# A deformable convolution's tile loads: y positions ahead of the row blocks

**Trace summary.** How to read it: one execution, slowest core, us unless ns; L and a number is a source line. 1 busy time by engine, 2 the same in 40 slices (tenths; PEclk the granted TensorE clock), 3 DMA queues, 4 the chain that set the end, 5 groups by cost and what they waited for, 6 DMA issues and landing times.

```text
span 958.8 us, 24472 instructions
## 1 busy us (share of the span) xinstructions
PE 789.6 (82%) x9542; PEld 480.3 (50%) x9542; DVE 720.8 (75%) x998; ACT 571.2 (60%) x757; POOL 412.4 (43%) x452
## 2 busy tenths in 40 slices
PE   3989789433869970989998999999989899899986
PEld 3533458313329960545555555555555555555453
DVE  4697743204856782898898898898898889889886
ACT  3202143100333342788788788788888888889874
POOL 6200001000010007576766767766676676676630
PEclk9998897857899995999999999999999999999998
DMA  5000040124003469386876877868867868778650
GB/s 224 13 0 1 0 89 23 20 70 44 1 0 105 125 173 300 94 248 181 225 226 184 228 218 202 235 199 206 249 188 211 240 190 211 228 204 224 206 156 13
DMA packets 96882, 142.70 MB, mean 149 GB/s; under 512 B 42672, under 2 KB 80912, under 8 KB 92256
## 3 DMA queue, kind: packets, MB, share of 16 engines
q1 hardware_dynamic: 84096, 114.43, 42.7%
q0 software_dynamic: 12448, 25.35, 10.4%
q10 hardware_dynamic: 288, 2.21, 0.6%
HBM read 108.90 MB, written 14.68 MB: 129 GB/s over the span
## 4 chain that ended last, share of the span: by engine, by line
PE 45%; DMA 17%; DVE 13%; SPq 12%; ACT 6%; issue 6%; ACTq 0%; DVEq 0%
PE PS L1029 42%; DMA regW<-positions 11%; DVE X L764 4%; ACT regL L650 3%; DVE regH L919 2%; SPq L351 2%; SPq L354 2%; SPq L371 2%; DVE regW L967 1%; SPq L372 1%; PE PS L1152 1%; DMA X<-in_x 1%; DVE X L767 1%; DVE stats L768 1%; SPq L341 1%
## 5 line engine op out<-in xcount | busy, mean ns | idle before, releaser
L465 POOL DMA_INDIRECT regW<-patch_table,regW x384 | 376.3, 980 | 132.5 <-issue 107.3
L1029 PE MATMUL PS<-regL 64*128 64x384 f32 x1152 | 227.3, 509 | 17.7 <-DMA regW<-taps 17.2
L650 ACT ACTIVATE regL<-regW,spc 128x768 f32<-128x768 f32 x192 | 172.5, 925 | 67.5 <-DMA regW<-positions 31.6
L967 DVE SCALAR_TENSOR_TENSOR regL<-regL,PS 128x768 f32<-128x768 f32 x192 | 178.4, 951 | 45.2 <-PE PS L1029 40.2
L967 DVE SCALAR_TENSOR_TENSOR regW<-regW,PS 128x768 f32<-128x768 f32 x192 | 179.8, 950 | 33.1 <-PE PS L1029 31.6
L650 ACT ACTIVATE regW<-regW,spc 128x768 f32<-128x768 f32 x192 | 169.6, 924 | 39.1 <-PE PS L1029 24.8
L1029 PEld LDWEIGHTS PS<-regL 64*128 64x128 f32 x1152 | 101.1, 187 | 90.3 <-issue 25.1
L1029 PE MATMUL PS<-regL,regW 64*128 64x384 f32 x384 | 87.9, 535 | 34.9 <-DVE regL L967 21.1
L1029 PE MATMUL PS<-PAD,taps 128*128 128x512 f32 x224 | 104.5, 625 | 13.3 <-ACT PAD L516 12.6
L1029 PE MATMUL PS<-regL,spc 128*32 128x128 f32 x2560 | 110.4, 277 | 0.2 <-DVE regL L967 0.2
L1029 PEld LDWEIGHTS PS<-regL,spc 128*32 128x32 f32 x2560 | 80.4, 109 | 52.2 <-issue 48.5
(11 more groups left out here) (120 smaller groups left out, 816.3 us busy)
## 6 DMA issues: line engine op xcount, KB each, us to landing
regW<-positions SPq DMA_DIRECT2D x32, 1536.0 KB, 7.3
regL<-positions SPq DMA_DIRECT2D x64, 288.0 KB
patch_table<-regL SPq DMA_DIRECT2D x35, 256.0 KB, 3.0
regW<-patch_table,regW POOLq DMA_INDIRECT x384
regL<-positions SPq DMA_DIRECT2D x64, 96.0 KB
regW<-taps SPq DMA_DIRECT2D x64, 88.0 KB
regL<-taps SPq DMA_DIRECT2D x32, 160.0 KB
regL<-taps SPq DMA_DIRECT2D x32, 144.0 KB
```

Of the source, the lines that this page charges most:

```text
L465: eng.indirect_dma_start(G[:, u, q * 128:(q + 1) * 128], None, table_d, bass.IndirectOffsetOnAxis(ap=slot[:, u, q:q + 1], axis=0)).then_in ...
L650: eng.activation(hat_of(u, s), ys_of(u, s), ACT.Relu, bias=dn("row", s % WJ, s % WJ + 1)).then_inc(e_ready, 1)
L967: eng.scalar_tensor_tensor(out=e, in0=e, scalar=1.0, in1=PS[:, 2 * v:2 * v + 2, 0:GN], op0=ALU.min, op1=ALU.mult).then_inc(z_ready, 1)
L1029: return eng.matmul(out, lhsT, rhs, start=start, stop=stop)
```

**Starting point.**

- median of 3 executions: 957.93 us (957.85 to 960.85)
- the profiled execution: 960.6 us, span 958.8 us
- mean granted TensorE clock: 0.939
- TensorE busy: 789.6 us (82%)
- VectorE busy: 720.8 us (75%)
- ScalarE busy: 571.2 us (60%)
- GpSimd busy: 412.4 us (43%)
- chain that ended last, DMA regW<-positions (the y load): 11%
- ScalarE's y hats in regL (L650): idle before them for that load: 31.6 us
- y load: size, issue to landing: 1536.0 KB, 7.3 us
- DMA queue of SyncE (q1): 114.43 MB, 42.7% of 16 engines

**Task.**

```python
dsc = (h - mu) * jax.lax.rsqrt(var + EPS)          # h: depthwise 3x3, then 1x1
offset = conv2d(dsc, off_w, off_b)                 # 18 = 9 taps x (y, x) planes per image

def bilinear_gather(img, ys, xs):
    y0 = jnp.floor(ys); x0 = jnp.floor(xs)
    wy = ys - y0; wx = xs - x0
    # corner(yi, xi, w) reads img[yi, xi] times w, 0 outside the image
    return corner(y0, x0, (1 - wy) * (1 - wx)) + corner(y0, x0 + 1, (1 - wy) * wx) \
         + corner(y0 + 1, x0, wy * (1 - wx)) + corner(y0 + 1, x0 + 1, wy * wx)

ys = base_y + ky[None, :, None, None] + off[:, :, 0]
xs = base_x + kx[None, :, None, None] + off[:, :, 1]
sampled = bilinear_gather(x, ys, xs)               # x is dsc here
out = jnp.einsum('bckhw,ock->bohw', sampled, w.reshape(w.shape[0], C, K))
# then a layer norm over the channels, a sigmoid, dsc * gate, and the residual sum
```

**Patch.** In each tile's loads, for all tiles but the first two, the row blocks go to the end: x positions (4 DMAs), y positions (1 DMA), row blocks (7 DMAs). The wait on `e_ready` stays ahead of the y positions, and so is now ahead of the row blocks too. No instruction is added or taken away.

```diff
             def load(t, u):
                 eng.wait_ge(rows_done, (t - 1) * NS)
                 load_x(t, u)
-                load_rows(t, u)
                 eng.wait_ge(e_ready, (t - 1) * NS)
                 load_y(t, u)
+                load_rows(t, u)
```

**Forecast.** The prediction took TensorE as the fullest engine, 441.72 of 480 us, waiting mostly for VectorE and once a period for ScalarE's copy. Removing the copy wait was taken as 7 us: 957.9 - 7 = 951 us, range 943 to 958.

**Effect.** The changed kernel takes 950.11 us (median of 5 executions, 949.07 to 951.05); the kernel before, run beside it, 960.85 us (5 executions, 957.85 to 962.18). The ratio is 0.99, with a 95% interval of 0.9877 to 0.9923: faster by 1.1%. The profiled execution took 949.74 us with a span of 947.9 us; that of before had a span of 958.8 us, 10.9 us more.

A forecast was written before the change was run, and what follows sets the result against it.

The forecast's parts named there:

- The direction and the range: Whole kernel: faster by over 0.3% at chance 0.67, within 0.3% 0.20, slower 0.13; range 943 to 958 us.
- The stall per period: TensorE's centering waits for ScalarE's copy: 0.37 us in the period shown, 5.6 us over 15, some 8 us by the window.
- It won't land 4.93 us earlier, because the burst is bound by transfer: The y load, issued 4.93 us earlier, gains only the time of 544 KB of row blocks, an estimated 2.6 us.
- The row blocks' margin: Row blocks, moved to the burst's end near 608.6, land some 1.7 us before TensorE wants them, about 610.3.
- The way to a slower kernel that I named: Row blocks behind y land about 0.8 us late for TensorE, 15 stalls of together 12 us, time 963 us; slower 0.13.
- The waits for VectorE stay: In the pipeline, TensorE's waits for VectorE, most of what it still waits for, are not changed by the new order.

**Why the prediction was right, and where a step of it was off.**

**The main cause.** The changed kernel is 1.1% faster, 950.11 against 960.85 us, because TensorE no longer stands ahead of its centering matmul for ScalarE's copy of the turned sums (the copy that the centering reads, once in two tiles). These waits were 9.3 us of the 10.9 us between the two spans and are 0 after. The chain was: y positions late, ScalarE idle for about 2 us in front of four y hats (its instructions that read these positions), the copy behind the hats late, the centering late. With the loads left in the old order and only the copy moved up behind the first hat, the kernel took 950.92 us, while ScalarE still waited 36.3 us for the y positions. So the late hats themselves cost nothing that shows; the copy queued behind them cost it all. Of the other 1.6 us between the spans about 1 us lies ahead of the first load that the change reorders, so it isn't the change's.

**The time.** I forecast 951 us, from 957.9 us less 7 us. The gain was 10.7 us between the medians, since the kernel before had a median of 957.9 us in three executions and of 960.85 us in five; its time scatters more than that of the changed one. The direction and the range held. That the figure came within 1 us is luck: the start was 2.9 us too low and the gain 3.7 us too small, and the two nearly cancel.

**The stall per period: right in kind, under-sized.** I took TensorE's wait of 0.37 us in one period, and 6.9 us from 450 to 930 us, and settled on 7 us for all. My own rows gave some 8 us for the whole pipeline, and I went below them without a reason. Before, the wait was 0.2 to 0.8 us in most periods, but 1.65 us in one and 1.93 us in the last, where y landed 16.0 and 16.2 us after the tile's first load instead of about 14.8 us. The whole pipeline had 9.3 us, and the last stretch alone shortened by 1.7 us. After the change the thirteen periods are all 34.6 us long: with ScalarE's wait for the y load gone, its scatter is gone as well.

**"It won't land 4.93 us earlier, because the burst is bound by transfer": the step that failed.** I said that y, issued 4.93 us earlier, gains only the 544 KB of row blocks that moved behind it, 2.6 us. It gained 3.1 us (14.7 us after the tile's first load before, 11.6 us in the changed kernel, measured with ScalarE made to wait for it early), which is near, but the reason was wrong for the old order. In the old order the late issue set the landing, but for some 0.3 us. With 2.25 us of tiny DMAs added between the row blocks and y, y landed 2.0 us later by the median, and the periods at full clock grew by 1.8 us. With sixteen tiny DMAs in place of the row blocks, y was issued 7.5 us after the first load to engines at a share of 0.13 and landed at 15.5 us, no sooner than before. A high DMA share around a load doesn't show that the load waits for the bytes ahead of it; x, gathers, row blocks and y itself all were in that share. In the new order y is issued 4.9 us sooner and loses 1.8 us of it, since it takes 8.9 us from issue to landing instead of 7.1.

The closeness of 2.6 us is luck in part. The 212 GB/s that I divided by are the mean of 480 us; at the 365 GB/s of the window from 606 to 608 us, just ahead of y's landing, 544 KB are an estimated 1.5 us, less than the 1.86 us that ScalarE waited.

That bytes ahead can hold a load was seen too: with a store of 1 MB put ahead of y it took 9.5 us from issue to landing. The Trainium skill, DMA: Bandwidth & Descriptors, "Queues, rings and completion order", says that each DMA engine takes the descriptors of a ring in their order. The 9.5 us agree with it. The row blocks ahead of y were nearly through when y's turn came: y took 7.2 us behind them by the median, and 6.9 us with the tiny DMAs between. How much of the 1.8 us is the x loads ahead of y, and how much the row blocks behind it, no run separates. With seven tiny DMAs between x and y in the new order it still took 8.7 us in one tile. That points to the row blocks behind y, but it isn't shown: from 440 us on ScalarE waited for y in two tiles only, and the others say nothing of its landing.

**The row blocks' margin: right.** I expected them near the end of the burst, 1.7 us before TensorE wants them. In the changed kernel the traffic ends at most 14.1 us after the first load and TensorE takes them at 16.4 us, so at least 2.3 us are left. With their issue made later by some 2 us the kernel took 949.04 us and nothing was lost; later by some 4.5 us it took 987.58 us, with TensorE idle for them in every period. The way to a slower kernel that I named is real, and lies between these two.

**"The waits for VectorE stay": right.** After the change TensorE stands 18.4 and 11.6 us for VectorE's products from 440 to 920 us; it was 18.4 and 10.8 us from 450 to 930 us before. They and TensorE's own work (449.2 of these 480 us) are what is left of the 34.6 us.

**What to carry to other kernels.**

Follow a late load beyond the engine that waits for it. ScalarE's 2 us a period were harmless in themselves, and what cost time was a small copy for another engine, queued behind the work that the load fed; moving either the load or the copy gave the same 1%. On a queue that issues a dozen DMAs a tile at some 0.7 us each, order them by when they are wanted, put a large one ahead of many small ones that have time, and measure when the last in line lands against when it is wanted: here 2 us of delay of the last ones cost nothing and 4.5 us cost 4%. To tell late issue from slow transfer, put DMAs with hardly any bytes in the place of the ones ahead, and look at the time from issue to landing. Read it over many tiles, and not from the length of a period alone: a longer wait can also bring the clock down, and that adds to the period.

**What the runs showed of the hardware.**

- A DMA of 128 bytes on SyncE's queue took 0.30 to 0.31 us of issue (2.17 us for seven, 4.73 us for sixteen), where one row-block load took 0.5 to 0.7 us. I had expected the same 0.65 us for both. Right behind the y load, in the changed kernel, two row-block loads took 0.92 and 0.90 us to issue, where they had taken 0.67 and 0.54 us.
- With a store of 1 MB put ahead of y, TensorE's granted clock fell from 1.00 to 0.50 (from 2.4 to 1.2 GHz) when it had stood idle about 3 us, and stayed there for nearly 7 us though TensorE was busy again. In the whole run TensorE's busy time rose by 33.5 us, beside its waits for the copy, which rose from 9.3 to 43.5 us. It isn't a sharp line in idle time: with seven tiny DMAs put ahead of y in the old order, idle times of 2.29 to 2.40 us were followed four times by a centering of 2.07 us, and others of up to 2.62 us by one of 1.13 us. After 3.64 us there the centering still took 1.11 us, and the clock fell 1 us after TensorE had begun again. The Trainium skill, TensorE: Matmul & The Clock Gate, "Part 1: The HAM clock gate", names 1.2 GHz as the state of an idle engine and 2.4 GHz as that of a busy one. The rows show these two levels, and the lower one also during the first 6 us of work after the idle time.
- In the changed kernel's pipeline, where TensorE waits for VectorE alone, all thirteen periods were 34.6 us long, within 0.03 us; with the y load on the path they went from 34.85 to 36.34 us.
